# Softplus in one ScalarE activation, Q projection in groups of 256 and 260 columns, experts picked by comparison

**Profile.** One profiled execution on the slowest core, in us unless ns is written; L12 is line 12 of the kernel. 1 busy time (PEld: TensorE's weight loads), 2 busy tenths in 40 slices (PEclk: granted clock), 3 DMA queues, 4 the chain that ended last, 5 costly groups with the idle time before them and its releaser, 6 DMA issues.

```text
span 998.2 us, 20296 instructions; the slowest of 8 cores (990.0 to 998.2 us)
## 1 busy us (share of the span) xinstructions
PE 902.9 (90%) x6816; PEld 820.8 (82%) x6816; DVE 686.3 (69%) x1579; ACT 561.5 (56%) x1239; POOL 695.7 (70%) x979
## 2 busy tenths in 40 slices
PE   4786989898989898989999999999999998987995
PEld 1666979897989898989898989898988987876884
DVE  4447675859595868586868586868685876334997
ACT  1755656657675767566667576757675651222331
POOL 4478786778787888787888788878887876121441
PEclk9787979899999999999999899999998999997998
DMA  4203030212121212112221222122212121510200
GB/s 112 64 12 78 17 82 12 56 30 56 44 57 43 55 46 56 44 52 49 52 48 52 49 52 49 52 49 52 49 52 49 31 49 31 181 48 1 79 17 21
DMA packets 112357, 50.48 MB, mean 51 GB/s; under 512 B 53248, under 2 KB 107648, under 8 KB 112256
## 3 DMA queue, kind: packets, MB, share of 16 engines
q1 hardware_dynamic: 112256, 49.20, 19.5%
HBM read 37.06 MB, written 12.12 MB: 49 GB/s over the span
## 4 chain that ended last, share of the span: by engine, by line
PE 74%; DVE 7%; issue 7%; ACT 4%; DMA 4%; POOL 3%; SPq 0%; POOLq 0%; DVEq 0%; ACTq 0%
PE a L1542 25%; PE ch L1542 11%; PE lvF L1542 11%; PE lvL L1542 8%; PE tiL L1542 7%; PE tiF L1542 7%; PE a L1628 2%; DMA scr_A<-NTK 1%; PE a L1649 1%; DMA blk<-scr_A 1%; DVE tiF L1191 1%; DMA R<-in_xT 1%; DVE tiF L1199 1%; DVE tiL L1203 1%; DVE bY L1194 1%
## 5 line engine op out<-in xcount | busy, mean ns | idle before, releaser
L603 POOL TENSOR_TENSOR NTK<-NTK,PB 128x256 f32<-128x256 f32 x192 | 125.9, 656 | 98.1 <-issue 85.9
L1040 DVE SCALAR_TENSOR_TENSOR pre<-a,const,pre 128x1023 f32<-128x1023 f32 (+1 forms) x144 | 157.8, 1096 | 21.8 <-ACT pre L740 21.0
L1542 PE MATMUL lvF<-FF,NTK 128*128 128x128 f32 (+3 forms) x896 | 129.0, 290 | 6.7 <-DVE AT L1105 2.9
L1542 PEld LDWEIGHTS lvF<-FF,NTK 128*128 128x128 f32 (+3 forms) x896 | 115.6, 187 | 10.8 <-issue 6.0
L1542 PE MATMUL lvL<-FL,NTK 128*128 128x64 f32 (+3 forms) x896 | 110.6, 269 | 6.7 <-ACT NTK L832 4.7
L877 ACT COPY U<-ch 128x128 f32<-128x128 f32 x128 | 34.2, 268 | 144.4 <-PE ch L1542 144.1
L1542 PEld LDWEIGHTS lvL<-FL,NTK 128*128 128x128 f32 (+3 forms) x896 | 105.8, 190 | 10.2 <-POOL FL L573 5.3
L606 POOL TENSOR_TENSOR FF<-FF,PB 128x512 f32<-128x512 f32 x96 | 107.8, 1123 | 0.0
L1542 PE MATMUL a<-xh,whh 128*128 128x512 f32 (+1 forms) x192 | 78.8, 410 | 1.7 <-DVE pre L1040 1.7
L1542 PE MATMUL ch<-U,KRt 128*128 128x128 f32 x224 | 53.6, 323 | 27.0 <-ACT U L877 27.0
L1542 PE MATMUL a<-xh,whl 128*128 128x512 f32 (+1 forms) x192 | 74.3, 387 | 0.0
(11 more groups left out here) (333 smaller groups left out, 2654.1 us busy)
## 6 DMA issues: line engine op xcount, KB each, us to landing
wh<-in_heads SPq DMA_DIRECT2D x16, 512.0 KB, 4.1
scr_A<-NTK SPq DMA_DIRECT2D x32, 256.0 KB, 2.3
TM<-scr_T SPq DMA_DIRECT2D x16, 512.0 KB, 4.2
TT<-scr_TT SPq DMA_DIRECT2D x16, 512.0 KB, 5.7
fsp<-in_experts SPq DMA_DIRECT2D x6, 384.0 KB, 3.6
ow<-in_o_w SPq DMA_DIRECT2D x16, 128.0 KB, 3.0
wh<-in_experts SPq DMA_DIRECT2D x3, 384.0 KB, 4.6
R<-in_xT SPq DMA_DIRECT2D x2, 512.0 KB, 7.8
```

Source lines behind the costliest of these rows:

```text
L603: nc.gpsimd.tensor_tensor(kl, kl, bcast(pl[:, :, 1:2], [P, C * HALF // n, n]), ALU.mult)
L1040: nc.vector.scalar_tensor_tensor(dst, src, w, dst, ALU.mult, ALU.add).then_inc(conv_done if back == HALO else conv_step, 1)
L1542: return nc.tensor.matmul(o, l, r, start=start, stop=stop)
```

**Timings so far.**

| what | value |
|---|---|
| time, median of 3 runs | 997.18 us (996.21 to 998.78) |
| span of the profiled execution (slowest core) | 998.2 us |
| TensorE busy | 902.9 us (90%) |
| ScalarE, VectorE, GpSimd busy | 561.5, 686.3, 695.7 us |
| TensorE in the chain that ended last | 74% |
| TensorE busy from 400 to 450 us, granted clock there | 46.93 us, 0.98 |
| TensorE waited for the copy of U (ScalarE, line 877), 350 to 750 us | 14.0 us in 16 waits |
| TensorE waited for R (VectorE, line 1219), 350 to 750 us | 4.8 us in 7 waits |

**Task.**

```python
def _short_conv(x, w):                     # K = 4 taps
    xp = jnp.pad(x, ((0, 0), (K - 1, 0), (0, 0)))
    return silu(sum((xp[:, i:i + T, :] * w[:, i] for i in range(K))))

q = l2norm(_short_conv(x @ q_w, q_conv_w)) * Dk ** (-0.5)      # H = 16 heads of 128
k = l2norm(_short_conv(x @ k_w, k_conv_w))
v = _short_conv(x @ v_w, v_conv_w)
gk = -exp(A_log)[:, None] * softplus(x @ f_w1 @ f_w2 + dt_bias)
beta = sigmoid(x @ b_w)
# for each head, over t, with a state S of 128 x 128:
S = S * exp(g_t)[..., None]
err = v_t - k_t @ S
S = S + b_t * outer(k_t, err)
o_t = q_t @ S
# then
gate = x @ g_w1 @ g_w2 + g_b2
o = o * rsqrt(mean(o * o) + 1e-5) * o_norm_w * sigmoid(gate)
x = layernorm(x + o @ o_w)
probs = softmax(x @ Wr.T + bias)           # E = 16 experts
val, idx = top_k(probs, 2)
w = val / (sum(val) + 1e-9)
out = layernorm(x + sum over the two picked experts of w * ((silu(x @ Wg) * (x @ Wu)) @ Wd) + the shared expert)
```

**Modification.** Softplus becomes one ScalarE activation for each half. The Q projection has 516 columns as before; they were 4 and 512 and are now 256 and 260, in the same two banks, and the high and low parts of the input are laid out so that a group may cross the border of the halves. TensorE's projection of the second half waits for Softplus where it waited for Relu. The two experts are picked by comparing each probability with the second largest (ties go to the lower index through a rank), where their indices were found and compared. In the block solve the wait behind the last operation of a step is put in front of the next step, and some waits of the start are moved to their first use (these last and the order of the declarations are left out here).

```diff
-        fsp = sb("fsp", [P, HALVES, 4, TH])
+        soft = sb("soft", [P, HALVES * EXPERT_COLS])
+        fsp = soft[:, 0:HALVES * TH].rearrange("p (s n) -> p s n", s=HALVES)
...
-        qtail_ps = A[1][:, TH - TAPS:]
+        q_ps = TH - QHALF + TAPS
...
# GpSimd
-            @of_head(0)
-            def softplus_a(n, s):
-
-                pool.wait_ge(f_relu, half(n, s))
-                pool.wait_ge(f_sub, half(n, s))
-                nc.gpsimd.tensor_tensor(fsp[:, s, 3], fsp[:, s, 0], fsp[:, s, 3], ALU.subtract).then_inc(f_add, 1)
-
-            @of_head(0)
-            def softplus_b(n, s):
-                pool.wait_ge(f_add, half(n, s))
-                pool.wait_ge(f_ln, half(n, s))
-                nc.gpsimd.tensor_tensor(fsp[:, s, 3], fsp[:, s, 3], fsp[:, s, 2], ALU.add).then_inc(f_sum, 1)

...
# ScalarE
                 act.wait_ge(proj_done, cv(n, x))

                 wait(act, silu_done, cv(n, x) - 1)
-                src, dst = (A[2], pre[:, 0:TH]) if x == CQ else (A12[:], pre[:])
+                src, dst = (A12[:, q_ps:q_ps + TH], pre[:, 0:TH]) if x == CQ else (A12[:], pre[:])
                 w = convw[:, "qkv".index(CONVS[x]), n, HALO:TAPS]
...
-            def f_start(n, s):
+            def f_s(n, s):
                 act.wait_ge(f_proj, half(n, s))

-                wait(act, f_sum, half(n - 1, s))
-                nc.scalar.activation(fsp[:, s, 1], A[0][:], ACT.Abs, bias=dtb[:, n:n + 1]).then_inc(f_abs, 1)
-                nc.scalar.activation(fsp[:, s, 0], A[0][:], ACT.Relu, bias=dtb[:, n:n + 1]).then_inc(f_relu, 1)
-
-            @of_head(0)
-            def f_e(n, s):
-                act.wait_ge(f_abs, half(n, s))
-                nc.scalar.activation(fsp[:, s, 1], fsp[:, s, 1], ACT.Exp, scale=-1.0).then_inc(f_exp, 1)
-
-            @of_head(0)
-            def f_w(n, s):
-                act.wait_ge(f_exp, half(n, s))
-                if s == L:
-                    act.wait_ge(gate_done, n + 1)
-                else:
-                    act.wait_ge(f_sub, half(n, L))
-                nc.scalar.activation(A[0][:], fsp[:, s, 1], ACT.Identity, bias=1.0).then_inc(f_w1, 1)
-
-            @of_head(0)
-            def f_l(n, s):
-                act.wait_ge(f_exp, half(n, s))
-
-                nc.scalar.activation(fsp[:, s, 2], fsp[:, s, 1], ACT.Ln, bias=1.0).then_inc(f_ln, 1)
+                wait(act, d_done, half(n - 1, s))
+                nc.scalar.activation(fsp[:, s], A[0][:], ACT.Softplus, bias=dtb[:, n:n + 1]).then_inc(f_soft, 1)

             @of_head(0)
             def f_d(n, s):

-                act.wait_ge(f_sum, half(n, s))
+                act.wait_ge(f_soft, half(n, s))

                 wait(act, lvl_upd[s], lev(n - 1, 0))
                 wait(act, blk_two[s], n)
-                nc.scalar.activation(dd[:, s], fsp[:, s, 3].rearrange("p (b n) -> p b n", b=C), ACT.Exp, scale=negA[:, n:n + 1]
+                nc.scalar.activation(dd[:, s], fsp[:, s].rearrange("p (b n) -> p b n", b=C), ACT.Exp, scale=negA[:, n:n + 1]
                                      ).then_inc(d_done, 1)

...
# ScalarE's order; f_start(n, L) and f_start(n, F) became f_s at the same places
-                f_e(n, L)
                 square_o(o)
                 copy_x(6, p, L)
                 copy_nbt(h)
                 gate(n)
-                f_w(n, L)
-                f_e(n, F)
-                f_w(n, F)
                 tap(n, CK)
                 copy_x(5, p, F)
                 copy_u(p, 0)
-                f_l(n, L)
-                f_l(n, F)
                 copy_u(p, 1)
                 copy_x(6, p, F)
...
# VectorE
                 if x == CQ:
-                    src, dst = A12[:, TH - back:HALVES * TH - back], pre[:, 0:TH]
+                    src, dst = A12[:, q_ps - back:q_ps + TH - back], pre[:, 0:TH]
                 else:
                     src, dst = A12[:, 0:HALVES * TH - back], pre[:, back:]
                 nc.vector.scalar_tensor_tensor(dst, src, w, dst, ALU.mult, ALU.add).then_inc(conv_done if back == HALO else conv_step, 1)
-
-            @of_head(0)
-            def f_low(n, s):
-
-                dve.wait_ge(f_w1, half(n, s))
-                wait(dve, d_done, half(n - 1, s))
-                nc.vector.scalar_tensor_tensor(fsp[:, s, 3], A[0][:], 1.0, fsp[:, s, 1], ALU.subtract, ALU.subtract).then_inc(f_sub, 1)

...
-            def step(ins):
+            def last_step(ins):

                 solved[0] += 1
                 ins.then_inc(solve_step, 1)
+
+            def step(ins):
+
+                last_step(ins)
                 dve.wait_ge(solve_step, solved[0])

             def block_pairs(t, n):
...
# VectorE, picking the experts
+            nc.vector.tensor_tensor(above[:], logit[:], bcast(top[:, :, 1:2], [P, C, E]), ALU.is_gt).then_inc(m_gt, 1)
             for b in range(C):
-                nc.vector.max_index(topi[:, b], top[:, b], logit[:, b]).then_inc(m_ti, 1)
+                nc.vector.scalar_tensor_tensor(rank[:, b], logit[:, b], top[:, b, 1:2], order[:], ALU.is_equal, ALU.mult
+                                               ).then_inc(m_eq, 1)
             nc.vector.tensor_tensor(tsum[:], top[:, :, 0], top[:, :, 1], ALU.add).then_inc(m_ts, 1)
-            dve.wait_ge(m_ti, C)
-            nc.vector.tensor_copy(topf[:], topi[:]).then_inc(m_tf, 1)
+            dve.wait_ge(m_eq, C)
+            dve.wait_ge(m_gt, 1)
+            nc.vector.scalar_tensor_tensor(rank[:], above[:], 2.0 * E, rank[:], ALU.mult, ALU.add).then_inc(m_rk, 1)
             dve.wait_ge(m_ts, 1)
             nc.vector.tensor_scalar(tsum[:], tsum[:], EPS_TOPK, None, ALU.add).then_inc(m_te, 1)
             dve.wait_ge(m_te, 1)
             nc.vector.reciprocal(tsum[:], tsum[:]).then_inc(m_tr2, 1)
+            dve.wait_ge(m_rk, 1)
+            for b in range(C):
+                nc.vector.max(rank8[:, b], rank[:, b]).then_inc(m_r8, 1)
+            dve.wait_ge(m_r8, C)
+            carry_wait()
+            for b in range(C):
+                nc.vector.scalar_tensor_tensor(wsel[:, b], rank[:, b], rank8[:, b, 1:2], logit[:, b], ALU.is_ge, ALU.mult
+                                               ).then_inc(m_s0, 1)
             dve.wait_ge(m_tr2, 1)
-            nc.vector.tensor_tensor(tw[:], top[:, :, 0:2], bcast(tsum[:].unsqueeze(2), [P, C, 2]), ALU.mult).then_inc(m_tw, 1)
-            dve.wait_ge(m_tw, 1)
-            dve.wait_ge(m_tf, 1)
-            for x, s in ((0, m_s0), (1, m_s1)):
-                for b in range(C):
-                    nc.vector.tensor_scalar(wsel[:, x, b], iot[:], topf[:, b, x:x + 1], tw[:, b, x:x + 1],
-                                            ALU.is_equal, ALU.mult).then_inc(s, 1)
             dve.wait_ge(m_s0, C)
-            dve.wait_ge(m_s1, C)
-            nc.vector.tensor_tensor(wexp[:, 0:E].rearrange("p e b -> p b e"), wsel[:, 0], wsel[:, 1], ALU.add).then_inc(m_we, 1)
+            nc.vector.tensor_tensor(wexp[:, 0:E].rearrange("p e b -> p b e"), wsel[:], bcast(tsum[:].unsqueeze(2), [P, C, E]),
+                                    ALU.mult).then_inc(m_we, 1)
...
# TensorE
                 if x == CQ:
-                    with_x(qtail_ps, n, at, L, slice(TH - TAPS, TH))
-                else:
-                    with_x(A[1], n, at, L)
-                with_x(A[2], n, at, F).then_inc(proj_done, 1)
+                    with_x(A[1][:, TH - QHALF:], n, at, slice(TH - TAPS, TH - TAPS + QHALF))
+                    with_x(A[2][:, 0:QHALF + TAPS], n, at, slice(TH - TAPS + QHALF, HALVES * TH)).then_inc(proj_done, 1)
+                else:
+                    with_x(A[1], n, at, slice(0, TH))
+                    with_x(A[2], n, at, slice(TH, HALVES * TH)).then_inc(proj_done, 1)

...
-                    wait(pe, f_sub, half(n - 1, F))
+                    wait(pe, gate_done, n)
                     wait(pe, acc_done, 2 * (n - 3))
                 else:
-                    pe.wait_ge(f_relu, half(n, L))
+                    pe.wait_ge(f_soft, half(n, L))
                 with_xfg(n, WF, s).then_inc(f_proj, 1)

             @of_head(0)
             def proj_g(n):
-                pe.wait_ge(f_relu, half(n, F))
+                pe.wait_ge(f_soft, half(n, F))
```

More of the change, by code:

```diff
@@ L40 @@
 EPS_NORM, EPS_L2, EPS_TOPK, EPS_LN = 1e-5, 1e-6, 1e-9, 1e-5
+QHALF = TH // 2
 WQ, WK, WV, WF, WG = 0, D, 2 * D, 3 * D, 3 * D + DK
@@ L89, in sems @@
             return [sem(f"{name}{k}") for k in range(n)]
-        xh, xl = (sb(n, [P, HALVES, KT, TH], FR) for n in ("xh", "xl"))
+        xh, xl = (sb(n, [P, KT, HALVES * TH], FR) for n in ("xh", "xl"))
         xfgh, xfgl = (sb(n, [P, HALVES + 1, TH], FR) for n in ("xfgh", "xfgl"))
@@ L165, in build @@
         hT = [over(5120 + TH * s, P) for s in range(2)]
-        we = [wh[:, 0:EXPERT_COLS]] + [fsp[:].rearrange("p s x n -> p (s x n)")[:, at:at + EXPERT_COLS] for at in (0, EXPERT_COLS)]
+        we = [wh[:, 0:EXPERT_COLS]] + [soft[:, at:at + EXPERT_COLS] for at in (0, EXPERT_COLS)]
         we += [pre[:, 0:EXPERT_COLS]]
@@ L172, in in_two @@
```

(95 more changed lines are left out.)

**Outcome.** The kernel now needs 0.68% less time.

| | before | after |
|---|---|---|
| median | 997.98 us (996.21 to 999.36, 4 runs) | 991.72 us (988.43 to 993.05, 4 runs) |
| ratio | | 0.9932, 95% interval 0.9909 to 0.9955 |
| span of the profiled execution (slowest core) | 998.2 us | 990.7 us |
| mean span of the eight cores in it | 994.0 us | 984.0 us |

What follows compares the result with a forecast made beforehand. The prediction took TensorE, working in program order, to bound the steady heads. From 997.2 us it took 6.4 for the net gain of the heads and 1 for the block solve, giving 989.8 us, range 982 to 999.

Steps and rivals of the forecast that it cites:

- TensorE's saving: Q projection on TensorE: twelve matmuls of 256 or 260 columns take 1.45 us, saving 0.70 us per head, 11 us over 16.
- The step that failed: L half on ScalarE: table loads end the copy of U near 412.1 instead of 411.3; TensorE waits some 0.3 us.
- The count of loads: ScalarE's table loads: Softplus needs its own table, so about 7 loads a head for 5, at 1.28 us each.
- The net of a turn: Each head on TensorE: the Q projection's saving less the wait for the copy of U, 0.4 us net, 6.4 us altogether.
- fewer waits in VectorE's block solve: Block solve on VectorE: fewer waits there may give 1 us in the whole kernel.
- The picking: Picking experts by comparison: about as many small VectorE operations, beside TensorE's first expert matmuls; under 1 us.
- The way to slower: Loads delay Silu of Q, its squares and copies 2 us; TensorE waits 1.2 us a head; 1005 us; slower 0.12.

**Why the prediction came near, and for which reasons it did not.**

The main cause of the measured 6 us is the Q projection in groups of 256 and 260 columns; more than half of what it brings to the slowest core is taken back, mainly by the table loads around Softplus. With the new groups alone the kernel took 0.9842 of the time before (15 us less), with everything but the groups 1.0084 (8 us more), with both 0.9932. With all of the change but Relu in the place of Softplus, which takes five table loads out of a turn (the decays then come from another function), it took 0.9789. Below, a turn is one pass of the loop over the heads, an undisturbed one has TensorE's full granted clock (2.4 GHz) from end to end, and the lead is how much earlier in the turn TensorE is than in the kernel before.

**TensorE's saving.** The forecast was 0.70 us in each turn, from 12 matmuls at 0.12 us in place of 0.67 and 1.48 us. Measured: 1.53 us for the projection, 0.62 less, and a lead of 0.64 behind it. This held at the full clock. In the second turn of the kernel before (core 0) TensorE waited 1.8 us for ScalarE ahead of 44.40 us, and from 45.5 to 55.7 us its granted clock was 0.50 (1.2 GHz). There the saving is larger; TensorE in that stretch:

```profile
48.99 0.35 PE L1542 MATMUL a<-xh,whh 128*128 128x4 f32 x1
...
50.27 0.77 PE L1542 MATMUL a<-xh,whh 128*128 128x512 f32 x1
...
52.98 0.63 PE L1542 MATMUL a<-xfgh,whh 128*128 128x512 f32 x1
```

Six matmuls of 4 columns take 1.28 us there and six of 512 take 2.71. The changed kernel's groups of 256 started 0.21 us apart at that level, 12 x 0.21 = 2.6 us, so about 1.4 us are saved in such a turn. The forecast priced every turn at the full clock. Turns 2 to 4 gained 3.4 us, about as much as turns 5 to 15 together (3.0), each good to about 1 us. The groups brought it: without them those three turns took 147.3 us before and 147.2 with the rest of the change, with them 143.8 and 143.9.

The Trainium skill, "TensorE: Matmul & The Clock Gate", section "Back-to-back issue gap", says that the spacing of such pairs is set by the weight load as well as by the matmul, and its section "LDWEIGHTS (loading the stationary operand)" gives columns / 1.2 ns for the load, an estimate of 107 ns for 128. The trace agrees: 4 columns were spaced at 0.11 us and 256 at 0.12, so a group of 4 costs nearly as much as one of 256.

**A wait that the sum did not have.** 0.16 us of the lead is lost to VectorE's additions to the output, which still hold the bank that the projection for Softplus writes. It is lost with the new groups alone as well: there the lead falls from 0.65 to 0.48 us at the same place.

**The step that failed.** The forecast took back 0.3 us a turn through the copy of U on ScalarE: it was to end 0.8 us later and TensorE to need it 0.7 earlier. It starts 0.4 us later than before in the turn (11.64 us for 11.23) and ends at 11.91; TensorE needs it 0.48 us earlier, at 12.27, and does not wait. The loss is 0.38 us and comes by another way: two table loads (1.28 us each, less one pass saved), Silu of Q 0.74 us later in the turn, GpSimd's product of q, then its product of k, then the TensorE matmuls that read that product (level 0 of the decays of the core's own 512 tokens). The prediction followed ScalarE's results to TensorE and not those that reach it through GpSimd, whose product ended 1.00 us ahead of its use in the trace of before: a slack that could have been read. Three runs show the way. With Relu in place of Softplus, a turn took 48.73 us for 49.11; with all seven loads kept and one of them moved to where ScalarE mostly waits anyway, 48.85; with the Q projection put back to groups of 4 and 512 columns and the rest of the change kept, TensorE is level with before up to that point and 0.54 us behind after it. That the loss (0.38) is near the forecast one (0.3) is luck: the path was another.

**The count of loads** was forecast as 7 a turn for 5, and is 7. The Trainium skill, "ScalarE: Activation LUTs", section "What ACT_TABLE_LOAD costs", gives 1283 ns for the load, as here, and about 1380 ns of drain on top. No such drain is seen here: the pass before the load at 491.97 ends at 491.95, and Softplus starts at 493.27. The measurement decides; the price of such a load in this kernel is 1.3 us.

**The net of a turn** was forecast as 0.4 us and is 0.16 at full clock: 0.10, and 0.07 from fewer waits in VectorE's block solve, 1.1 us in 16 turns, as forecast (1). At the end of the turns read, TensorE's wait for VectorE's R is 0.63 us in the four kernels with the new solve and 0.68 and 0.70 in the two with the old one. Over turns 5 to 15 the gain is 0.27 us a turn (3.0 us in 11 turns). The total (991.7) came near 989.8 all the same because parts that were not in the sum made up for it: the first turns at the lower clock, and the start, where nothing hides the softplus chain. That they come to just about what was missing is luck as well. At the start TensorE waited for ScalarE in the kernel before (core 0):

```profile
22.68 0.80 PE L1542 MATMUL a<-xfgh,whh 128*128 128x512 f32 x1 [1.35 <-ACT fsp L781]
...
25.68 0.79 PE L1542 MATMUL a<-xfgh,whh 128*128 128x512 f32 x1 [1.35 <-ACT fsp L781]
```

and does so for less in the changed one:

```profile
19.84 0.80 PE L1509 MATMUL a<-xfgh,whh 128*128 128x512 f32 x1 [0.78 <-ACT soft L769]
...
22.27 0.80 PE L1509 MATMUL a<-xfgh,whh 128*128 128x512 f32 x1 [0.78 <-ACT soft L769]
```

The first turn took 31.8 to 32.7 us in the four kernels with the shorter chain and 33.7 and 34.0 in the two with the old one. Another 1.4 us of the difference between the two profiled executions lies ahead of all turns, where the inputs land; it was 9.3 to 10.7 us in the six kernels and follows no edit.

**The picking** was forecast at under 1 us. VectorE's stretch fell from 3.79 to 3.05 us, but the time from its start to the first sum of an expert only from 8.29 to 8.18 us: the cast behind it, which ran beside a subtraction on GpSimd, took 1.99 us instead of 1.36.

**The way to slower** was that the loads delay Silu of Q and what follows it on ScalarE, at 1.2 us of waits a turn. Its first step is the one that came, in smaller size and by way of GpSimd: Silu of Q is 0.74 us later and TensorE loses 0.38. Without the new groups it loses 0.54 us there, and the kernel is slower than before (1.0084).

**What stays open.** The new groups alone gained 0.66 us a turn over turns 5 to 15 (7.3 us), where undisturbed turns gained 0.47. The rest goes with the granted clock, 0.978 there for 0.974, and 0.968 in the kernel with the groups put back. Over whole executions the mean granted clock was 0.944 before, 0.943 with the groups put back, 0.949 with the new groups alone, 0.951 in the changed kernel, 0.953 with one load moved and 0.955 with Relu in place of Softplus (means of 4 to 12 executions). So the kernels whose turns are shorter mostly have more clock, but not in strict order, and what makes it so was not tried. How much of the groups' gain the loads take back also depends on the measure: 0.31 of 0.47 us in an undisturbed turn, 9 of 15 us by the slowest core, but a third by the mean of the eight cores (992.4 us before, 980.0 with the new groups alone, 984.2 in the changed kernel, which ran at another time). The picking, the new solve and the waits moved at the start were not run alone either; what is said of them is read from traces of kernels that have them all.

**What to carry to other kernels.**

A small group of columns pays a whole weight load: where a product needs a few columns more than a bank holds (516 for 512 here), split it in the middle. Here 12 matmuls of 256 and 260 columns took 1.53 us where 6 of 4 and 6 of 512 took 2.15. An activation with a table of its own that replaces five passes is cheaper in sum and can still be dearer: follow what comes behind the load on its engine, through every other engine, to the one that sets the pace, and read the slack at the end of each such chain from the trace; a pass of one column can put the load where the engine waits anyway (the turn fell from 49.11 to 48.85 us, by the ratios the kernel from 0.9932 to 0.9846). Count the loads behind it as well: two Softplus in a turn cost five. Then look at the stretches that are not the steady state: here the first four turns brought about as much as the other eleven.

**What the runs showed of the hardware.**

Softplus does not share a table with Silu or Tanh: each of the two in a turn made a load ahead of it, and the Silu or Tanh behind it another, each 1.283 us. Square and the copies ran in between without one. Silu and Tanh can share one: with Relu in place of Softplus, Silu of V made a load, and Silu of Q, Tanh and Silu of K ran behind it without any, 2 loads a turn in all with the one for Exp. In the changed kernel Tanh, behind a Softplus, made a load (at 510.85 us on core 0), and Silu of K behind it another (at 524.41). So the two Softplus of a turn brought five loads, one of them between two functions that could have shared a table.

A cast on VectorE beside a subtraction on GpSimd ended just behind it in the two cases below, though it began 0.87 us after it in one and 0.14 in the other. Before (VectorE, then GpSimd) and after:

```profile
918.72 1.36 DVE L1461 CAST xfgh<-NTK 128x512 fp32r<-128x512 f32 x1
```

```profile
917.85 1.94 POOL L612 TENSOR_TENSOR xl<-kd,xh 128x768 fp32r<-128x768 f32 x1 [13.44 <-ACT xh L904]
```

```profile
908.32 1.99 DVE L1424 CAST xfgh<-NTK 128x512 fp32r<-128x512 f32 x1
```

```profile
908.18 1.85 POOL L605 TENSOR_TENSOR xl<-kd,xh 128x768 fp32r<-128x768 f32 x1 [13.70 <-ACT xh L872]
```

The cast ends 0.29 us after the subtraction in the first pair and 0.28 in the second; the same cast with GpSimd idle took 0.43 us. So most of the 0.7 us that VectorE saved ahead of it went into the longer cast (1.99 us for 1.36).
